# A pre-norm attention and ternary feed-forward layer: biases in the weight rows, x read in place, other homes and another order for the small operations

## What was changed

The biases enter through the weights: each token's transposed value gets the constant S_N added, and each weight row is shifted so that its sum is the row's bias; the separate bias products of keys and values (one in four) go. `x` is loaded once, group by group, and read in place; `xs` goes. The negated maxima are written into PSUM (`nmax` is a part of the bank `psQ`). The negated mean, the variance with epsilon and `rmsd` are computed on GpSimd. VectorE does all four maxima and both biases of a step before it takes up the value remainder and the addition of the earlier group. All three low parts of the probabilities are made on GpSimd at the start of the next step, and their high parts on ScalarE after the four exponentials. Near the end the up projection of the last group comes after the down projection of the third from last. Loops are written out, and semaphores are split by producer.

```diff
+        nmax = psQ[:, 8:8 + TILES]
...
-                nc.scalar.copy(xT_hi[:, n % 2, :], psT[:, :]).then_inc(xhi_ready, 1)
+                    nc.scalar.activation(xT_hi[:, n % 2, :], psT[:, :], ACT.Copy, bias=S_N).then_inc(xhi_ready, 1)
...
+            def augment_weights():
+
+                act.wait_ge(shift_ready, 1)
+                for m in (1, 0, 2):
+                    last = nc.scalar.activation(w_aug[:, m, :], w_nat[:, m, :], ACT.Identity,
+                                                bias=w_shift[:, m:m + 1])
+                    last.then_inc(aug_ready, 1)
...
+            for s in range(A_END):
+                x_head(s + 1)
+                exp(s, 0)
+                exp(s, 1)
+                if s + 1 < A_END:
+                    kq_head(s + 1)
+                exp(s, 2)
+                exp(s, 3)
+                for j in range(P_SPLIT):
+                    p_head(s, j)
+                v_head(s)
...
-            def roots(n, i):
+            def roots(n):
                 u = n % 2
-                pool.wait_ge(norm_stats, n + 1 + i)
+                pool.wait_ge(stats_ready, n + 1)
+                nc.gpsimd.tensor_scalar(nmean[:, u, :], mv[:, u, 0, :], -1.0, 0.0, ALU.mult, ALU.add)
+                nc.gpsimd.tensor_scalar(mv[:, u, 2, :], mv[:, u, 1, :], LN_EPS, S_N**-2 if n < A_END else 1.0,
+                                        ALU.add, ALU.mult).then_inc(var_ready, 1)
...
+            def root_meansq(s):
+                g = s - A_END
+                pool.wait_ge(meansq_ready, g + 1)
+                nc.gpsimd.tensor_tensor(rms[:, :], meansq[:, :], p_half[:, 0, :], ALU.pow).then_inc(rms_pow, 1)
+                pool.wait_ge(rms_pow, g + 1)
+                if g >= 1:
+                    pool.wait_ge(rrms_ready, g)
+                nc.gpsimd.tensor_scalar(rmsd[:, :], rms[:, :], RMS_EPS, S_H, ALU.add, ALU.mult).then_inc(rms_ready, 1)
...
+            for s in range(A_END):
+                if s >= 1:
+                    for j in range(P_SPLIT):
+                        p_rest(s - 1, j)
+                    roots(s + 2)
+                    apply_norm(s + 2)
...
+            for s in range(A_END, B_END):
                 if s + 2 < B_END:
...
+                    roots(s + 2)
+                    apply_norm(s + 2)
+                if s > A_END:
+                    root_meansq(s - 1)
+                add_squares(s, 0)
+                if s < B_END - 1:
+                    add_squares(s, 1)
...
+            for s in range(A_END):
+                x_rest(s + 1)
+                maximum(s, 0)
+                maximum(s, 1)
+                exp_bias(s, 0)
+                maximum(s, 2)
+                maximum(s, 3)
+                exp_bias(s, 1)
+                if s >= 1:
+                    v_rest(s - 1)
+                if s >= 2:
+                    add_attention(s - 2)
                 if s == 0:
...
+                if s + 2 >= A_END:
+                    norm_reciprocal(s + 2)
+                token_stats(s + 3)
+                if s + 1 < A_END:
+                    kq_rest(s + 1)
+                combine_stats(s + 3)
+                divide_values(s)
...
-                nc.tensor.matmul(bank, m_lo[:, :], xT_hi[:, n % 2, :], start=False, stop=False)
-                nc.tensor.matmul(bank, c_mix[:, :], big[:, :], start=False, stop=True).then_inc(k_done, 1)
+                nc.tensor.matmul(bank, m_lo[:, :], xT_hi[:, n % 2, :], start=False, stop=True).then_inc(k_done, 1)
...
-                    last = nc.tensor.matmul(psV[:, t, :], big[:, 0:P], bv_mix[:, :], start=False, stop=True)
+                    last = nc.tensor.matmul(psV[:, t, :], lo, wv_hi[:, :], start=False, stop=True)
...
+            for s in range(A_END + 1, B_END):
+                if s + 1 < B_END:
+                    transposes(s + 1)
+                project_up(s)
+                sum_squares(s - 1)
+                project_down(s - 1)
+            sum_squares(B_END - 1)
+            project_down(B_END - 1)
```

More of the change, by code:

```diff
@@ L41 @@
 S_W = 2.0**12
-S_M = 2.0**8
+S_M = 2.0**6
 S_P = 2.0**12
@@ L152, in build @@
         psW = psQ
+        nmax = psQ[:, 8:8 + TILES]
+        x_loaded = [sem(f"x{g}_loaded") for g in range(GROUPS)]
         w_loaded = sem("w_loaded")
         bcol_loaded = sem("bcol_loaded")
-        bv_loaded = sem("bv_loaded")
         up_loaded = sem("up_loaded")
         dn_loaded = sem("dn_loaded")
-        x_loaded = sem("x_loaded")
-        xs_loaded = [sem("xs_loaded_even"), sem("xs_loaded_odd")]
-        consts_ready = sem("consts_ready")
         ident_ready = sem("ident_ready")
-        prep = sem("prep")
+        pool_a = sem("pool_a")
+        pool_b = sem("pool_b")
+        consts = sem("consts")
+        b_ready = sem("b_ready")
+        part_max = sem("part_max")
+        part_ready = sem("part_ready")
+        rows_ready = sem("rows_ready")
+        shift_ready = sem("shift_ready")
+        aug_ready = sem("aug_ready")
+        mcol_ready = sem("mcol_ready")
+        diag_ready = sem("diag_ready")
+        tot_ready = sem("tot_ready")
+        rcp_ready = sem("rcp_ready")
+        mscale_ready = sem("mscale_ready")
+        vscale_ready = sem("vscale_ready")
+        m_split = sem("m_split")
+        wv_split = sem("wv_split")
         pe_prep = sem("pe_prep")
-        act_prep = sem("act_prep")
-        rcp_ready = sem("rcp_ready")
+        pe_weights = sem("pe_weights")
+        mhi_ready = sem("mhi_ready")
+        wvhi_ready = sem("wvhi_ready")
         wsum_ready = sem("wsum_ready")
@@ L215, in build, with dve_tiles, pool_tiles, xn_dve_count @@
         stored = sem("stored")
-        pool_gate = sem("pool_gate")
-        dve_gate = sem("dve_gate")
-        sp_gate = sem("sp_gate")
         EXP_SCALE, OUT_SCALE, M_SCALE, V_SCALE, T_UP, T_DN, NT_UP, NT_DN = range(8)
[L230 to L248, removed]
+        POOL_TILES = 2
+        def dve_tiles(n):
+            if n == 0:
+                return range(0, 2)
+            if n == 1:
+                return range(0, TILES)
+            return range(POOL_TILES, TILES) if n >= A_END + 2 else range(0)
+        def pool_tiles(n):
+            return [t for t in range(TILES) if t not in dve_tiles(n)]
+        def xn_dve_count(n):
+            return sum(1 for m in range(n + 1) if len(dve_tiles(m)))
+        def xn_pool_count(n):
+            return sum(1 for m in range(n + 1) if pool_tiles(m))
         HI_ON_ACT = (0, 2)
-        POOL_TILES = 2
         def h_chunk(s, c):
@@ L277, in _ @@
         def _(sp):
-            sp.dma_start(xs[:, 0, :], x_v[0]).then_inc(xs_loaded[0], 16)
+            sp.dma_start(x[:, 0, :], x_v[0]).then_inc(x_loaded[0], 16)
             sp.dma_start(w_nat[:, :, :], w_d).then_inc(w_loaded, 16)
[L280 to L307, removed]
+            sp.dma_start(x[:, 1, :], x_v[1]).then_inc(x_loaded[1], 16)
+            sp.dma_start(ffn_w[:, 0, :], wup_d).then_inc(up_loaded, 16)
+            sp.dma_start(ffn_w[:, 1, :], wdn_d).then_inc(dn_loaded, 16)
+            for g in range(2, GROUPS):
+                sp.dma_start(x[:, g, :], x_v[g]).then_inc(x_loaded[g], 16)
+            for g in range(GROUPS):
+                sp.wait_ge(x3_ready, g + 1)
+                sp.dma_start(out_v[g], x[:, g, :]).then_inc(stored, 16)
             sp.wait_ge(stored, 16 * GROUPS)
@@ L313, in _, with key_query_head, value_weight_head @@
             act.dma_start(b_col[:, :], bcol_d).then_inc(bcol_loaded, 16)
[L314 to L332, removed]
+            def augment_weights():
[4 more added lines that the diff above has]
+                    last.then_inc(aug_ready, 1)
+            def key_query_head():
+                act.wait_ge(mscale_ready, 1)
+                act.wait_ge(pe_weights, 1)
+                nc.scalar.activation(m_hi[:, :], psS[0][:, 0:P], ACT.Identity,
+                                     scale=scl[:, M_SCALE:M_SCALE + 1]).then_inc(mhi_ready, 1)
+            def value_weight_head():
+                act.wait_ge(vscale_ready, 1)
+                act.wait_ge(pe_weights, 2)
+                nc.scalar.activation(wv_hi[:, :], psS[2][:, 0:P], ACT.Identity,
+                                     scale=scl[:, V_SCALE:V_SCALE + 1]).then_inc(wvhi_ready, 1)
             def weight_sums():
@@ L421, in _ @@
-            run_steps(act, step)
+            augment_weights()
+            x_head(0)
+            key_query_head()
+            value_weight_head()
+            weight_sums()
+            kq_head(0)
+            for s in range(A_END):
[9 more added lines that the diff above has]
+                v_head(s)
@@ L424, in _ @@
+            for s in range(A_END, B_END):
+                gelu(s, 0)
+                if s + 1 < B_END:
+                    x_head(s + 1)
+                for c in range(1, FC):
+                    gelu(s, c)
+                    h_head_and_square(s, c - 1)
+                h_head_and_square(s, FC - 1)
         @block.gpsimd
         def _(pool):
```

(185 more changed lines are left out.)

578 lines of the change are left out of this document (153 added, 425 removed).

## What the kernel has to compute

```python
def attn(x, W, b):
    q, k, v = jnp.split(jnp.einsum('bsd,fd->bsf', x, W) + b, 3, axis=-1)
    a = jax.nn.softmax(jnp.einsum('bik,bjk->bij', q, k) / k.shape[-1], axis=1)
    return jnp.einsum('bij,bjk->bik', a, v)

def ternary_linear(x, w):
    w_t = jnp.sign(w) * (jnp.abs(w) > 0.5 * jnp.mean(jnp.abs(w)))
    rms = jnp.sqrt(jnp.mean(x * x, axis=-1, keepdims=True))
    return jnp.einsum('bsd,fd->bsf', x / (rms + 1e-8), w_t)

x = x + attn(layernorm(x), W, b)
h = gelu(ternary_linear(layernorm(x), w_up), approximate=False)   # 512 features
x = x + ternary_linear(h, w_down)
```

## Baseline

| quantity | value |
|---|---|
| time, median of three runs | 161.14 us (160.66 to 161.46) |
| span of the profiled execution | 159.0 us |
| instructions | 3709 |
| busy: TensorE (PE) | 132.7 us, 83% |
| busy: VectorE (DVE) | 140.4 us, 88% |
| busy: ScalarE (ACT) | 100.8 us, 63% |
| busy: GpSimd (POOL) | 107.2 us, 67% |
| VectorE busy from 31.0 to 88.7 us (attention) | 55.67 us of 57.70 |
| VectorE busy from 88.7 to 150.0 us (mostly feed-forward) | 54.77 us of 61.30 |

### Its profile

One profiled execution on the slowest core, in us unless ns is written; L12 is line 12 of the kernel. 1 busy time (PEld: TensorE's weight loads), 2 busy tenths in 40 slices (PEclk: granted clock), 3 DMA queues, 4 the chain that ended last, 5 costly groups with the idle time before them and its releaser, 6 DMA issues. The chain is left out here.

```text
span 159.0 us, 3709 instructions
## 1 busy us (share of the span) xinstructions
PE 132.7 (83%) x1146; PEld 99.6 (63%) x1146; DVE 140.4 (88%) x434; ACT 100.8 (63%) x210; POOL 107.2 (67%) x121
## 2 busy tenths in 40 slices
PE   3967759985989899898959199988799979799890
PEld 1334435935758495857657197957497849459790
DVE  3779999999999999999999899989899987887842
ACT  2064475955949494968759955894946894989000
POOL 2424957788595767785849597695969598762820
PEclk9999968999999999999999758999968999978998
DMA  3514950100201010100100100010105101010111
GB/s 143 171 66 132 326 208 0 66 0 6 66 2 68 0 66 0 66 4 0 66 0 4 66 34 32 8 64 2 66 0 198 66 0 66 4 66 0 70 66 66
DMA packets 5089, 9.28 MB, mean 58 GB/s; under 512 B 594, under 2 KB 724, under 8 KB 5076
## 3 DMA queue, kind: packets, MB, share of 16 engines
q1 hardware_dynamic: 4640, 8.59, 15.0%
q10 hardware_dynamic: 436, 0.53, 1.1%
HBM read 4.92 MB, written 2.10 MB: 44 GB/s over the span
## 5 line engine op out<-in xcount | busy, mean ns | idle before, releaser
L465 POOL TENSOR_TENSOR p_lo<-prob,p_hi 128x512 f16<-128x512 f32 x23 | 26.4, 1159 | 14.2 <-ACT p_hi L363 14.2
L357 ACT ACTIVATE prob<-psS,nbias,scl 128x512 f32<-128x512 f32 x32 | 24.7, 780 | 12.1 <-DVE nbias L686 12.1
L459 POOL TENSOR_SCALAR xn<-xs,nmean,rstd 128x128 f32<-128x128 f32 x44 | 22.5, 526 | 12.0 <-DVE rstd L729 7.2
L953 PE MATMUL psO<-v_hi,p_hi 128*128 128x128 f16 x96 | 19.2, 230 | 9.2 <-DVE x L717 9.2
L473 POOL TENSOR_TENSOR sqs<-sq 128x512 f32<-128x512 f32 x15 | 19.7, 1333 | 3.5 <-PE psQ L981 3.5
L680 DVE TENSOR_REDUCE nmax<-psS 128x1 f32<-128x512 f32 x32 | 20.6, 677 | 0.0
L383 ACT ACTIVATE sq<-h 128x512 f32<-128x512 f32 x31 | 19.0, 642 | 0.5 <-POOL sqs L473 0.5
L955 PE MATMUL psO<-v_hi,p_lo 128*128 128x128 f16 x96 | 19.3, 231 | 0.0
L954 PE MATMUL psO<-v_lo,p_hi 128*128 128x128 f16 x96 | 19.3, 231 | 0.0
L344 ACT CAST xT_hi<-psT 128x512 f16<-128x512 f32 x16 | 9.4, 586 | 15.2 <-PE psT L904 15.1
L374 ACT ACTIVATE h<-psS 128x512 f32<-128x512 f32 x31 | 17.9, 603 | 0.0
(11 more groups left out here) (152 smaller groups left out, 419.5 us busy)
## 6 DMA issues: line engine op xcount, KB each, us to landing
xs<-in_x SPq DMA_DIRECT2D x8, 256.0 KB, 2.7
x<-in_x SPq DMA_DIRECT2D x1, 2048.0 KB, 9.3
xs<-x SPq DMA_DIRECT2D x8, 256.0 KB, 2.3
out<-x SPq DMA_DIRECT2D x8, 256.0 KB, 2.1
ffn_w<-in_w_up_t ACTq DMA_DIRECT2D x1, 256.0 KB, 4.8
ffn_w<-in_w_down_t ACTq DMA_DIRECT2D x1, 256.0 KB, 4.8
w_nat<-in_w SPq DMA_DIRECT2D x1, 192.0 KB, 2.9
b_v<-in_b_v ACTq DMA_DIRECT2D x2, 0.5 KB
```

Source lines behind the costliest of these rows:

```text
L357: nc.scalar.activation(out, psS[j][:, :], ACT.Exp, bias=nbias[:, j:j + 1], scale=scl[:, EXP_SCALE:EXP_SCALE + 1], accum_out=psums[:, j:j + ...
L459: last = nc.gpsimd.tensor_scalar(xn[:, u, t * D:(t + 1) * D], xs[:, u, t * D:(t + 1) * D], nmean[:, u, t:t + 1], rstd[:, u, t:t + 1], ALU. ...
L465: nc.gpsimd.tensor_tensor(p_lo[:, s % 2, j, :], prob[:, j, :], p_hi[:, s % 2, j, :], ALU.subtract).then_inc(plo_ready, 1)
L953: nc.tensor.matmul(psO[:, t, :], hi, v_hi[:, u, j, :], start=(j == 0), stop=False)
```

## A guess before measuring

The prediction took a loop between VectorE and TensorE to bound the attention steps, and GpSimd to set the feed-forward period after the change. It summed 161.1 + 4.0 (attention) - 2.0 (feed-forward) = 163.1 us, range 159.0 to 167.5 us.

## Timing with the edit

Slower: a run takes 3.9% more time than it did.

The changed kernel takes 168.3 us (median of four runs, 166.0 to 170.1) against 161.0 us: a ratio of 1.039, with an interval of 1.031 to 1.047. The profiled execution took 166.0 us, with a span of 164.1 us against 159.0 us.

What follows compares the result with a forecast made beforehand.

Steps and rivals of the forecast that it cites:

- the feed-forward term: Feed-forward steps: `rmsd` moves to GpSimd, whose round then sets the period at about 8.1 us, from 8.42: -2.0 us over seven steps.
- the start and the crossing: Start: dropped bias pieces and added row sums about cancel; crossing from attention to feed-forward: no term in the sum.
- The attention term: Attention steps, VectorE-TensorE loop: bias -0.84 us, maxima and bias ahead of the addition +1.28 + 0.23; +4.0 us over six steps.
- The rival of the prediction: Attention steps: VectorE's work alone sets the step, giving about 149 us with the feed-forward gain; chance of faster 0.24.

## Looking back

### Why the prediction was right in direction and wrong in its parts

**The main cause.** Two placements made the kernel slower. With both undone its span fell from 164.1 to 151.5 us, and the kernel took 153.3 us against 160.6 us before; so the rest of the change, taken together, gains 7.3 us, and the two placements turned this gain into a loss. The three small statistics on GpSimd cost the feed-forward steps: with the old orders of the attention steps, moving them back to VectorE took the span from 158.0 to 151.5 us and the stretch of four feed-forward steps from 37.92 to 31.84 us. The new orders of VectorE, ScalarE and GpSimd in the attention steps cost those: putting all three back took the span from 164.1 to 158.0 us and five attention steps from 46.34 to 40.66 us. These 6.5 and 6.1 us are no fixed prices, for the two act on each other: with the new orders kept, the statistics back on VectorE alone made the kernel no faster (169.5 us).

**The direction and the size.** Slower was forecast, at 163.1 us with an upper bound of 167.5 us. The ratio of 1.039 gives 167.3 us, just inside this bound, and the median of all runs, 168.3 us, lies above it. The step that failed is the feed-forward term: -2.0 us was forecast for seven steps, and four of them alone cost 8.0 us. That the direction came out is in part luck. The attention steps, for which the prediction expected the loss, lost 2.5 us over five steps, while the start and the crossing from attention to feed-forward, both put at zero, gained 5.2 us. By these stretches the kernel would have been 2.7 us faster; what made it slower is the feed-forward part, which was forecast as a gain.

**The attention term came out, its account only in part.** The prediction said that the loop of addition, weighing, transposes, copy and correction sets the step, that the maxima in PSUM save 0.84 us in it, and that two more maxima and a bias ahead of the addition cost 1.51 us: +0.67 us a step. The period went from 8.70 to 9.28 us, +0.58 us, and VectorE, with less work, sat idle 2.08 us before each correction. The short bias is 0.22 us in all 16 places; before, with its input in SBUF, it took up to 1.07 us. That it is the place of the input, and not another neighbour on GpSimd, is seen where both placements are undone. There the bias again runs beside GpSimd's low parts, as it did before (the first row is of the kernel before, where the bias began at 62.48 us and took 1.07 us; the other two are of the kernel with both undone):

```profile
61.25 2.27 POOL L465 TENSOR_TENSOR p_lo<-prob,p_hi 128x512 f16<-128x512 f32 x2 [1.11 <-ACT p_hi L363]
...
50.87 2.28 POOL L428 TENSOR_TENSOR p_lo<-prob,p_hi 128x512 f16<-128x512 f32 x2 [1.14 <-ACT p_hi L338]
52.19 0.22 DVE L560 TENSOR_SCALAR nbias<-psQ,scl 128x2 f32<-128x2 f32 x1
```

The Trainium skill, "VectorE: DVE Perf Modes", section "Why PSUM operands drop a tier", says that the fast mode that needs both SBUF read ports is closed to a PSUM operand. The equal 0.22 us agree with that.

**What the attention term did not see.** The loop was read as VectorE's order alone. With only VectorE's order put back the step was 9.6 us at a granted clock of 1.00, not shorter: the value remainder took 1.29 us beside GpSimd's grouped low parts, and ScalarE began the copy of the transposes 1.1 us after they had ended, behind three high parts and `v_hi` (60.12 to 61.24). Only with all three orders back was it 7.84 us. So the cost of the new orders is larger than the 0.58 us that before and after show: it is 9.28 - 7.84 = 1.44 us a step, of which the rest of the change hid 0.86 us. These are close to the prediction's 1.51 and 0.84 us, but it put the whole cost down to VectorE's order, and undoing that order by itself gained nothing. At 7.84 us TensorE was busy for 7.62 us of the step.

**The feed-forward term failed in two sizes.** The first is the period that it started from. 8.42 us was that of one step; four steps of the kernel before, from the 11th to the 15th start of `xT_lo` on VectorE (the correction, one per step, counted from 0), took 31.91 us, 7.98 us each, and from there the forecast 8.1 us is no gain at all. The second is GpSimd's round. The prediction took GpSimd's 6.6 busy us and three new operations at an estimated 0.3 us each, which is 7.5 us, and put the round at 8.1 us without saying what the other 0.6 us are. Measured, the round was 9.57 us. The three operations took 1.06, 0.20 and 0.20 us, with the gaps before the next one 1.68 us; the 0.20 us ones were below the estimate, and the first began together with VectorE's low part and ended 0.05 us after VectorE's next operation. The power took 1.43 us instead of 1.00 us while VectorE's low parts ran, as in some steps before. The Trainium skill, "SBUF — State Buffer", section "Who interferes with whom", says that VectorE and GpSimd share a port pair under an exclusive lock, taken by VectorE for operations with two SBUF inputs or in a two-port mode, and that the later one waits in full. The first operation's trace agrees, and shows that GpSimd waited through two such VectorE operations in a row; the power's 0.43 us are less than the 0.57 us for which the low parts still ran when it began. Of the wait of 1.86 us that GpSimd had in the kernel before, 0.59 us remain, since the reciprocal in the middle of the round still is VectorE's; that is about what the prediction's 8.1 us left unnamed. VectorE then waited for that round, 2.08 and 1.19 us a step.

That it is this part and not the written out program is shown by the kernel before with these operations moved and one scaling put into ScalarE's copy: four feed-forward steps went from 31.91 to 37.65 us and the whole kernel from 160.7 to 163.6 us. That this is less than 5.7 us comes from the start up to the third correction, 2.2 us shorter, and the crossing from attention to feed-forward, 2.7 us shorter (28.49 to 25.78 us), against 2.0 us more in the attention steps and at the end.

**The last feed-forward steps.** Over the four steps from correction 11 to 15 the changed kernel took 39.89 us, and the same kernel with the old attention orders 37.92 us. But from correction 11 to the end of the program they took the same, 60.60 and 60.86 us, so the new orders cost nothing there. Each of the two has one step of 11.0 us with a low granted clock in it. In the changed kernel it is the last of the four, and its windows show TensorE's row (us, busy, granted clock, DMA share, GB/s):

```profile
132.00:136.00 4.00, 2.31 (x16) 0.86 0.17 66
136.00:141.00 5.00, 5.00 (x35) 0.50 0.02 3
```

TensorE was busy 2.31 of 4 us, and then had a granted clock of 0.50, the lower of its two levels, for 5 us in which it was busy throughout. No run changed the clock by itself, so how much of the loss it holds is open; a step at 1.00 throughout took 9.57 us as well.

**The start and the crossing** were put at zero and gained 3.0 and 2.2 us. The causes are not separated. With the statistics alone moved, the gains were 2.2 and 2.7 us. But the crossing was short also with the old orders and the statistics on VectorE (25.69 us, and 25.37 us with them on GpSimd), and the kernel before had a granted clock of 0.60 in the second step of its crossing, where these two had 1.00. At the start the same pair differs by 1.6 us (32.75 and 31.11 us).

**The rival of the prediction**, that VectorE's work alone sets the attention step and about 149 us result, did not come out: VectorE had less work and sat idle. Even with the old orders and the statistics on VectorE the kernel took 153.3 us.

### What to carry to other kernels

Before small operations are moved to an engine with idle time, add up that engine's round per step with its waits for the others, and look whether the operations will stand beside large operations of VectorE: 0.2 us became 1.06 us here. Take the period from several steps: one step's 8.42 us stood for a mean of 7.98 us. Where several engines run in fixed orders, judge a new order by the whole loop across all of them; putting back VectorE's order alone made the step longer (9.6 us instead of 9.28 us), all three made it 1.44 us shorter. A part that loses can hide one that gains: the change without two of its placements is 4.6% faster than the kernel before.

### What the runs showed of the hardware that was not expected

A GpSimd operation of 0.20 us took 1.06 us, through two VectorE operations in a row (0.67 and 0.42 us); the prediction's bound for one was 0.76 us. The other way round, VectorE operations on four elements a partition took 1.16 and 1.23 us when GpSimd had just begun its own; the step with the second still took 7.93 us. A VectorE operation on two elements a partition took 1.07 us beside GpSimd's low parts with its input in SBUF, and 0.22 us beside the same low parts with its input in PSUM.
